# Selective-scan network on one core: dt parts get memory of their own, the x load of the next unit moves up, the first chunk's stores and loads are reordered

### What does this kernel compute?

```python
xn = (x - mu) / jnp.sqrt(var + 1e-05) * norm_w + norm_b          # x is already layer-normed once
delta, B_ssm, C_ssm = jnp.split(xn @ x_proj_w.T, [R, R + N], axis=-1)
delta = jax.nn.softplus(delta @ dt_proj_w.T + dt_proj_b)
A = -jnp.exp(A_log)
C_used = C_ssm[:, jnp.arange(L) % CHUNK, :]
def step(h, inp):
    dt, b, xt, c = inp
    h = jnp.exp(dt[:, :, None] * A) * h + dt[:, :, None] * b[:, None, :] * xt[:, :, None]
    return h, jnp.einsum('bdn,bn->bd', h, c)
...
return (y + x * D_param) @ out_proj_w.T
```

### Which lines change?

The high and middle parts of dt get a tensor of their own (`dt_low`, no longer a view of `ux`). The load of the next unit's x waits for the unit's B parts instead of its stored dt parts and stands at the step `u_soft` of the unit, ten entries ahead of its old place. The units start at group 0 instead of 2, and their steps that write PSUM bank 7 are no longer let in at the first group of a chunk. In the prologue the first chunk's x store on the sync queue comes behind the three dt stores; the second unit's x is loaded directly behind the first chunk's dt and B rows; the stores of the rest of unit 0 wait until the first chunk's x and B have landed; ScalarE issues the first chunk's x loads before it computes the late `rstd`, and only GpSimd waits for that.

```diff
--- before.py
+++ after.py
@@ -173,7 +173,7 @@
     uxn, ue, ur = (sb(n, [P, DH, UNIT]) for n in ("uxn", "ue", "ur"))
     flat = lambda v: v.rearrange("p a b -> p (a b)")
     x_parts = sb("x_parts", [P, 3, 4 * D + 2], BF16)
-    dt_low = ux[:, :, :].bitcast(BF16).rearrange("p i (h t) -> p (i h) t", t=UNIT)
+    dt_low = sb("dt_low", [P, 2 * DH, UNIT], BF16)
     dt_lo = sb("dt_lo", [P, DH, UNIT], BF16)
     b_parts = sb("b_parts", [P, UT, 3, STATE], BF16)
     small = lambda n: flat(ux)[:, UT * STATE * n:UT * STATE * (n + 1)].rearrange("p (i n) -> p i n", n=STATE)
@@ -261,7 +261,7 @@
 
 def wait_prologue(k, q):
 
-    for name, n in (("u_xlo", 1), ("u_dtlo", 1), ("u_blo", 1), ("c_taken", 1), ("p_rstd", 2), ("p_mom", 3)):
+    for name, n in (("u_xlo", 1), ("u_dtlo", 1), ("u_blo", 1), ("c_taken", 1)):
         q.wait_ge(k.sem(name), n)
 
 
@@ -308,24 +308,25 @@
                 store_b(k, sp, s, 0, j)
             sp.wait_ge(sem("u_dthi"), 1)
             store_dt(k, sp, s, 0, 0, FIRST_T, "st_dt_first")
-            sp.wait_ge(sem("x_hi"), 1)
-            store_x(k, sp, s, 0, 0, FIRST_P, "st_x_first")
             sp.wait_ge(sem("u_dtmid"), 1)
             store_dt(k, sp, s, 0, 1, FIRST_T, "st_dt_first")
             sp.wait_ge(sem("u_dtlo"), 1)
             store_dt(k, sp, s, 0, 2, FIRST_T, "st_dt_first")
+            sp.wait_ge(sem("x_hi"), 1)
+            store_x(k, sp, s, 0, 0, FIRST_P, "st_x_first")
             sp.wait_ge(sem("bstat_zero"), 1)
             sp.wait_ge(sem("rows_zero"), 1)
             sp.wait_ge(sem("st_dt_first"), DT_ST)
             sp.wait_ge(sem("st_b"), B_ST)
             load_rows(k, sp, s, 0, LOADS[0])
+            sp.q.dma_start(ux[:, :, :], x_in[:, UT:2 * UT, :]).then_inc(sem("u_ld"), 16)
+            sp.wait_ge(sem("tokens_ld0"), TOKENS_LD)
             for j in range(3):
                 store_dt(k, sp, s, 0, j, REST_T)
             sp.wait_ge(sem("u_xlo"), 1)
             for j in range(3):
                 store_x(k, sp, s, 0, j, REST_P)
             sp.wait_ge(sem("st_dt"), DT_ST)
-            sp.q.dma_start(ux[:, :, :], x_in[:, UT:2 * UT, :]).then_inc(sem("u_ld"), 16)
             load_rows(k, sp, s, 1, LOADS[0])
             sp.wait_ge(sem("st_x"), X_ST)
             sp.wait_ge(sem("xdiag_zero1"), 1)
@@ -410,10 +411,10 @@
             store_x(k, act, s, 0, 2, FIRST_P, "st_x_first")
             act.wait_ge(sem("p_c"), 1)
             act.q.copy(s["cmat"][:, 0, :], bank_c[:, 0:CSPAN]).then_inc(sem("c_taken"), 1)
-            both_rstd(1, late)
             act.wait_ge(sem("xdiag_zero0"), 2)
             act.wait_ge(sem("st_x_first"), X_ST)
             load_rows(k, act, s, 0, LOADS[1] + LOADS[2])
+            both_rstd(1, late)
 
         def on_dve():
             own = k.dve_own
@@ -592,7 +593,7 @@
     yield [("u_dt",), ("u_brest",)]
     yield [("u_abs",), ("u_bmid",)]
     yield [("u_relu",), ("u_blo",)]
-    yield [("u_soft",)]
+    yield [("u_soft",)] + ([("u_load_next",)] if u + 1 < UNITS else [])
     yield [("u_sum",)]
     yield [("u_dthi",), ("u_dtx",)]
     yield [("u_tx",), ("u_dtrest",), ("u_store_dt", 0), ("u_store_b", 0)]
@@ -601,7 +602,7 @@
     yield [("u_dtlo",), ("u_store_dt", 1), ("u_store_b", 1)]
     yield [("u_xrest",), ("u_store_b", 2)]
     yield [("u_xmid",), ("u_store_dt", 2)]
-    yield [("u_xlo",), ("u_store_x", 1)] + ([("u_load_next",)] if u + 1 < UNITS else [])
+    yield [("u_xlo",), ("u_store_x", 1)]
     yield [("u_store_x", 2)]
 
 
@@ -611,16 +612,13 @@
 AT_PACE = {*Z_WRITE, *Z_DONE, "scatter"}
 
 
-UNIT_LAG = 2
-
-
 def scan_schedule():
 
 
 
     routing, z, open_z, ending = [], 0, False, False
     units = [(u, list(unit_steps(u))) for u in range(1, UNITS)]
-    opens = lambda c, j: j in ((0, 1, 3, 5) if c < 3 else (1, 3) if c % 2 else (4, 6))
+    opens = lambda c, j: j in ((1, 3, 5) if c < 3 else (1, 3) if c % 2 else (4, 6))
 
     def stamp(name, *args):
         nonlocal z, open_z
@@ -670,8 +668,7 @@
                 yield stamp("first_out", c)
         elif gi < TOTAL + LAG:
             yield ("scan", gi - LAG)
-        if gi >= UNIT_LAG:
-            yield from advance(units, c, j)
+        yield from advance(units, c, j)
         yield from advance(routing, c, j)
         if c >= CHUNKS - 4 and routing and not any(name in AT_PACE for name, *args in routing[0][1][0]):
             yield from advance(routing, c, j)
@@ -831,7 +828,7 @@
                     load_rows(k, sp, s, c, LOADS[x[1]])
                 elif kind == "u_load_next":
                     u = x[0] + 1
-                    sp.wait_ge(sem("st_dt"), DT_ST * u)
+                    sp.wait_ge(sem("u_blo"), u)
                     sp.q.dma_start(ux[:, :, :], x_in[:, UT * u:UT * (u + 1), :]).then_inc(sem("u_ld"), 16)
                 elif kind == "u_store_dt":
                     u, j = x
@@ -1178,7 +1175,7 @@
                 elif kind == "u_dthi":
                     u = x[0]
                     act.wait_ge(sem("u_dt"), u + 1)
-                    act.wait_ge(sem("u_blo"), u + 1)
+                    act.wait_ge(sem("st_dt"), DT_ST * u)
                     act.q.copy(dt_parts[0], ue[:, :, :]).then_inc(sem("u_dthi"), 1)
                 elif kind == "u_xhi":
                     u, z = x
@@ -1391,6 +1388,8 @@
 
         def on_pool():
             wait_prologue(k, pool)
+            pool.wait_ge(sem("p_rstd"), 2)
+            pool.wait_ge(sem("p_mom"), 3)
             pool.q.memset(before[:, :], 0.0)
             for kind, *x in schedule:
                 if kind == "stream":
```

### Where does the old version spend its time?

How to read it: one execution, slowest core, us unless ns; L and a number is a source line. 1 busy time by engine, 2 the same in 40 slices (tenths; PEclk the granted TensorE clock), 3 DMA queues, 4 the chain that set the end, 5 groups by cost and what they waited for, 6 DMA issues and landing times.

```text
span 1254.3 us, 30137 instructions
## 1 busy us (share of the span) xinstructions
PE 1094.4 (87%) x12248; PEld 739.1 (59%) x12328; DVE 773.4 (62%) x914; ACT 526.8 (42%) x1327; POOL 324.6 (26%) x949
## 2 busy tenths in 40 slices
PE   3778888888887888877778999999999888999998
PEld 2545555556554565544544887777787446475565
DVE  5889999999999899999972111212110755342111
ACT  3667676776766667656641111111111111212110
POOL 5243544343345334343232111111111200000000
PEclk9999999899998899999998999999999998999999
DMA  6566746243342433423137612222201300000000
GB/s 156 127 164 143 181 117 203 59 96 88 70 126 72 97 87 74 116 63 66 36 123 259 233 63 102 97 102 78 77 17 34 118 1 1 1 18 1 17 17 18
DMA packets 183899, 110.24 MB, mean 88 GB/s; under 512 B 95517, under 2 KB 178336, under 8 KB 181408
## 3 DMA queue, kind: packets, MB, share of 16 engines
q1 hardware_dynamic: 178816, 98.78, 28.6%
q0 software_dynamic: 3456, 8.48, 1.8%
q10 hardware_dynamic: 1488, 1.05, 0.4%
HBM read 63.38 MB, written 43.90 MB: 86 GB/s over the span
## 4 chain that ended last, share of the span: by engine, by line
PE 53%; DVE 27%; issue 12%; ACT 3%; DMA 2%; POOL 2%; SPq 1%; another core or an unknown queue 0%; DVEq 0%; POOLq 0%; ACTq 0%
DVE h L1251 22%; PE psum L1566 11%; PE psum L1554 11%; PE psum L2068 9%; PE psum L2079 4%; PE psum L942 2%; PE psum L926 2%; PE psum L2011 2%; PE psum L907 1%; PE psum L893 1%; PE psum L975 1%; PE psum L2003 1%; PE psum L2055 1%; PE psum L2044 1%; PE psum L1542 1%
## 5 line engine op out<-in xcount | busy, mean ns | idle before, releaser
L1251 DVE TENSOR_TENSOR_SCAN h<-decay,psum 128x1024 f32<-128x1024 f32 x256 | 567.6, 2270 | 34.1 <-ACT psum L1093 25.0
L1085 ACT ACTIVATE decay<-psum 128x512 f32<-128x512 f32 x512 | 278.8, 598 | 49.5 <-PE psum L907 46.4
L926 PEld LDWEIGHTS psum<-xdiag,bstat 128*128 128x128 bf16 x4096 | 149.7, 100 | 123.6 <-DVE h L1251 87.9
L926 PE MATMUL psum<-xdiag,bstat 128*128 128x64 bf16 x4096 | 167.9, 196 | 24.8 <-DVE h L1251 22.4
L942 PE MATMUL psum<-h,cstat 128*32 128x512 f32 x1024 | 142.4, 632 | 3.6 <-ACT y_raw L1136 2.2
L1566 PE MATMUL psum<-shared,hid 128*128 128x256 f32 x640 | 139.5, 379 | 0.6 <-ACT hid L1607 0.6
L1554 PE MATMUL psum<-xdt,shared 128*128 128x320 f32 x512 | 139.2, 432 | 0.8 <-ACT xdt L1613 0.8
L1566 PEld LDWEIGHTS psum<-shared,hid 128*128 128x128 f32 x640 | 121.0, 190 | 17.2 <-issue 1.1
L1554 PEld LDWEIGHTS psum<-xdt,shared 128*128 128x128 f32 x512 | 97.2, 190 | 40.6 <-issue 1.0
L893 PE MATMUL psum<-shared 128*128 128x512 bf16 x179 | 55.1, 393 | 74.9 <-DVE h L1251 72.2
L907 PE MATMUL psum<-rows,shared 32*128 32x64 bf16 x4096 | 106.7, 192 | 14.3 <-DMA rows<-parts_d 9.4
(11 more groups left out here) (235 smaller groups left out, 1118.2 us busy)
## 6 DMA issues: line engine op xcount, KB each, us to landing
shared<-in_w SPq DMA_DIRECT2D x16, 1024.0 KB, 4.8
xdiag<-x_parts_d SPq DMA_DIRECT2D x124, 96.0 KB
rows<-parts_d SPq DMA_DIRECT2D x128, 48.0 KB
x_parts_d<-x_parts SPq DMA_DIRECT2D x14, 384.0 KB, 3.5
x_parts_d<-x_parts SPq DMA_DIRECT2D x21, 256.0 KB, 3.2
disp_d<-r_xl SPq DMA_DIRECT2D x4, 1305.0 KB, 8.1
xd<-disp_d SPq DMA_DIRECT2D x8, 652.5 KB, 6.3
picked_d<-r_xl SPq DMA_DIRECT2D x4, 1024.0 KB, 5.5
```

The lines of the kernel that those rows point to most:

```text
L926: ins = pe.q.matmul(to.rearrange("p d (s e) -> p s d e", e=2), bstat[:, c % 2, b, :], xdiag[:, c % 2, b, :, d, :], start=True, stop=True)
L1085: act.q.activation(decay[:, gi % NB, 8 * half:8 * half + 8, :], per_d(bank_a[half]), ACT.Exp).then_inc(sem("exp"), 1)
L1251: dve.q.tensor_tensor_scan(out=h[:, half_slot(c, half), ch:ch + G, :].rearrange("p d t -> p (d t)"), data0=decay[:, gi % NB, :, :].rearran ...
```

### What were the times without the change?

| | |
|---|---|
| median of 3 runs | 1250.88 us (1249.75 to 1252.13) |
| profiled execution | 1255.58 us, span 1254.3 us, granted clock 0.977 |
| VectorE busy in the span | 773.4 us |
| scan instruction, L1251 | x256, 567.6 us, mean 2270 ns, from 33.6 to 642.7 us |
| VectorE idle before L1251 | 34.1 us, of it 25.0 us released by the carry's copy into PSUM (ScalarE, L1093) |
| VectorE busy, 33.60 to 42.00 us | 7.39 us of 8.40 |
| VectorE busy, 87 to 97 us | 6.63 us of 10.00 |
| GpSimd idle before L1434 (norm of a unit) | 20.4 us in 6 waits for the x load |

### Faster or slower?

The kernel needs nearly the same time, 0.46% less.

| | before | after |
|---|---|---|
| median of 16 runs each | 1252.63 us (1248.31 to 1258.97) | 1247.39 us (1242.03 to 1249.59) |
| ratio after to before | | 0.9954, 95% interval 0.9937 to 0.9971 |
| profiled execution / span | 1255.58 / 1254.3 us | 1246.94 / 1245.6 us |
| first scan, last scan start | 33.6, 642.7 us | 32.1, 630.5 us |
| VectorE idle before scans | 34.1 us | 23.2 us |

What follows compares the result with a forecast made beforehand. VectorE's 256 scans of 2270 ns were taken as the bound; 2 + 3.4 + 1.6 + 1 = 8 us off 1250.9 gives 1243 us, with 0.5 us allowed back 1243.5 us, range 1238 to 1249.5 us.

Steps and rivals of the forecast that it cites:

- 2 us from an earlier first scan: Prologue: ScalarE issues the first chunk's x loads earlier, waiting only for the x stores; 2 us off the first scan's start.
- 3.4 + 1.6 + 1 us from waits for the next unit's x: Scan stage: the early load ends VectorE's idling at unit 2 (3.4), the next unit (1.6), the first and later ones (1).
- 0.5 us given back: Second chunk: needed about 1 us after its x lands, so a small loss is possible; 0.5 us allowed for it.
- unit work moves earlier by some groups: Scan stage: the units' steps run some groups sooner; claimed to change the time by nothing.
- The later units: Units after unit 2: vanished x waits give 1.6 us at the next, about 1 us for first and later ones together.
- The rival, a second chunk that comes late: First chunks: second chunk's x 6 us late, crowding on ScalarE and GpSimd 5 us more; 1254 us, chance of slower 0.06.

### Why was the prediction right, and where its steps missed?

The forecast was 1243.5 us, made of 2 us from an earlier first scan, 3.4 + 1.6 + 1 us from waits for the next unit's x, and 0.5 us given back. Measured were 1247.39 us beside 1252.63 us, a ratio of 0.9954 (0.9937 to 0.9971), and 0.9929 (0.9906 to 0.9953) when timed again: 5.8 and 8.9 us. Direction and size held.

**The main cause.** In the kernel before, the x load of unit 2 had to wait for the stored dt parts, because dt lay in the x buffer. The last of these stores was issued at 81.15 us, 0.6 us behind a zero fill of 1305 KB on the same queue, and the sync queue got on only at 89.10 us. GpSimd stood 4.28 us for x with the carries behind it, and VectorE, which sets the pace, idled 3.37 us. TensorE had idled too; its clock was 0.71 in the next 4 us, and VectorE idled another 1.39 us at 102.04, where 0.55 us were left once the fill stood later. From 50 to 110 us VectorE waited 6.1 us for the carry's copy, after the change 0.9 us. With the first fill moved three groups later and nothing else changed, the kernel before took 0.9971 (0.9948 to 0.9993) of its time, 3.6 us less, those waits were 1.9 us, and the x load went out at 84.31 us. So unit 2 is worth about 4 us, the largest single piece of the gain.

**The sum, piece by piece.** The traces are compared at the start of the 129th of the 256 scans, because near 400 us the clock differs between executions (see below). There the changed kernel was 9.8 us ahead (334.97 and 325.16 us; 9.7 in another execution), where the forecast had 8 for the whole: 2.1 us by the end of the first chunk, 0.8 from short stretches of the next two, 4.3 around unit 2, 2.2 around unit 3 and 0.4 behind it.

**The x waits: the right lever, read back one step too few.** The forecast took from the trace that VectorE lost 3.37 us to unit 2's x, which was so, and said that the early load removes it. It does: with the early loads and the old groups of the unit steps the ratio was 0.9921 (0.9892 to 0.9949). What it missed is that something else could remove it too. The forecast had read the wait back to the load and stopped there; the sync queue's own wait (3.5 us for the dt store) and the fill in the line above the store were one look further. And "unit work moves earlier by some groups; I count that as nothing" missed. With the x loads put back late and the unit steps left at their new groups, unit 2 cost VectorE nothing: the moved steps let the dt store and the x load out ahead of the fill. Either half of the change cures unit 2, and for unit 2 the two don't add. Beside the early loads, the moved steps were worth about 2 us more at the 129th scan of the traces, because the x stores too came out ahead of the fill; the launches don't show that (0.9921 without them, 0.9929 with them).

**The later units: 1.6 and 1 us, about right.** With only the x loads of units 2 to 7 put back late, the 129th scan started 3.8 us later than in the changed kernel. 1.0 of this arose in the first chunk, ahead of those loads, so 2.7 us are left for them, and unit 2 had no part in it. The launches allow it, with 0.9957 (0.9935 to 0.9978) beside 0.9929 (0.9906 to 0.9953), but their medians, 1246.09 and 1246.02 us, show nothing. A wait of GpSimd is not a loss of VectorE of the same size: at unit 2, waits of 2.3, 4.3 and 6.3 us in three kernels went with 0, 3.4 and 5.4 us; at unit 3, 4.2 us went with 0.8 us in the scan right after it (1.6 us with two more stretches near it), and 5.5 us with 2.2 us.

**The start: right mechanism, term of 2 us measured at 1.5.** ScalarE issued the first chunk's x loads at 24.64 instead of 26.80 us, and the first scan started at 32.11 instead of 33.61 us. The missing part: the inputs then waited for the B rows, whose loads the sync queue issued at 25.33 us. By the end of the first chunk the lead was 2.1 us, as the first x wait, of 4.84 us on GpSimd and 0.70 on VectorE, had gone too. With the old order of the first chunk's stores and loads put back alone, the first scan started at 33.7 us and the last one 1.3 us later. But the start is worth this only together with the rest. With the new start alone the launch took 1.0011 (0.9989 to 1.0033) of the time before: the x load of unit 2 went out at 89.09 us, as before, and VectorE idled 5.4 us there instead of 3.37.

**The 0.5 us given back at the second chunk: did not show.** VectorE idled 0.42 us at 41.5 us, still in the first chunk, and then no more than 0.2 us before any scan until 94 us. The rival, a second chunk that comes late, didn't come about.

**What the clock hid.** In the first trace of the changed kernel the last scan started 12.2 us earlier than before, but the span was only 8.7 us shorter. From 970 to 977 us TensorE ran at 1.2 GHz (granted clock 0.51), after 2.4 us without work: the first eight projection matmuls of the attention took 6.23 us, where another execution of the same kernel, after 2.2 us without work, took 3.67 us with the clock at 1.00 and had a span of 1242.5 us. So this part belonged to that execution and was not a price of the change. The same holds near 400 us in the scan stage: from 380 to 425 us VectorE waited 4.9 and 6.8 us for the carry's copy in two executions of the changed kernel, with a clock of 0.90 and 0.79 from 385 to 420 us, and 2.0 to 6.8 us over all kernels here. That is why last scans at 629 or 634 us say little about an edit. The Trainium skill, page "TensorE: Matmul & The Clock Gate", Part 1, says that idle time brings the array to half rate and that the place of the switch varies from run to run; the two traces of the changed kernel agree, with a clock of 0.91 and 1.00 for the same 40 us of work.

**What stays open.** How the gain divides beyond the 3.6 us of the fill: the intervals of the changed kernels overlap, and the launches of the kernel before spread by over 10 us, so pieces of 1 to 3 us are known from traces alone, mostly from one trace for each kernel. Why 9.8 us at the 129th scan became 5.8 us in one series of launches and 8.9 in another is not known either. That the spread of the launches comes from stretches at the lower clock is argued, not shown: no run sets the clock.

### What carries over to other kernels?

When an engine waits for a load, follow the wait back through the queue that issues it: which store does that queue wait for, and what large transfer stands just ahead of it? A bulk fill that nobody needs soon belongs behind the small transfers that something waits for; here moving it alone gave 3.6 us. And an early start is only worth what the next common wait leaves of it: with the new start alone, a lead of 2.0 us was gone at 94 us while that wait stood. Before two traces are compared, look for stretches where their granted clock differs: two executions of one kernel differed here by 3.1 us of span, more than several of the edits were worth.

### What did the runs show of the hardware?

A store of 128 KB that landed in 2.5 us as a rule was not landed 6 us after the end of its issue (81.15 + 1.95 us to 89.10 us) behind a fill of 1305 KB; with the fill behind it, the sync queue waited 0.4 us for the store and went on 3.5 us after its issue. The Trainium skill, page "DMA: Bandwidth & Descriptors", section "Queues, rings and completion order", says that each DMA engine consumes the descriptors of a ring in order. The trace agrees with that: the DMA engines were full (share 1.11 from 84 to 88 us) while the small store waited, and fill and store landed within 0.2 us of each other.

The clock: the same eight matmuls at the same place of the same kernel took 3.67 us in an execution with a granted clock of 1.00 there, and 6.23 us in one with 0.51. The spans of the two executions differ by 3.1 us, with the same scan stage.
